# 24 instead of 14 zero products in TensorE's warm-up

### Which function is being tuned?

```python
x = L0_attn_x
x = x + _L0_attn_ref(_layernorm(x), ...)  # 16 heads of 8, window of 128, latent attention, gate
x = x + _L0_ffn_ref(_layernorm(x), ...)   # mixture of 8 experts, top 2
x = x + _L1_attn_ref(_layernorm(x), ...)  # state-space layer, 64 states
x = x + _L1_ffn_ref(_layernorm(x), ...)   # two layers: window-64 attention and gated MLP
```

### What was edited?

The constant `WARM_UP` goes from 14 to 24. Nothing else is different: the ten additional products are the same instruction, at the same place in TensorE's order, ahead of the wait for the group "first".

```diff
-WARM_UP = 14
+WARM_UP = 24
```

### Where does the old version spend its time?

The page is one execution under the profiler, slowest core; times in us unless marked ns, Lnnn a source line. Parts: engine busy times, 40 slices in busy tenths (PEclk is TensorE's granted clock), DMA queues, the critical chain, the costliest instruction groups (busy, mean ns, idle before and its releaser), DMA issues. The chain is left out here.

```text
span 353.2 us, 5194 instructions; the slowest of 8 cores (344.9 to 353.2 us)
## 1 busy us (share of the span) xinstructions
PE 278.3 (79%) x1685; PEld 199.9 (57%) x1685; DVE 203.3 (58%) x599; ACT 155.7 (44%) x437; POOL 150.7 (43%) x241
## 2 busy tenths in 40 slices
PE   6888689998999986999688877058669787678655
PEld 2444466766678865884577743035448664457533
DVE  2388943476547543767975516935962436953221
ACT  1345355443544342445367154045453753534422
POOL 2898764623364576574536312302330605202220
PEclk9699555556899998999999969758957999656976
DMA  4389851000000000000100002000100002000000
GB/s 120 53 264 335 289 123 27 0 2 0 0 2 4 0 1 2 0 0 3 30 1 2 2 0 59 1 0 0 31 3 0 2 3 59 1 0 15 3 0 15
DMA packets 10699, 12.79 MB, mean 36 GB/s; under 512 B 4464, under 2 KB 8624, under 8 KB 10288
## 3 DMA queue, kind: packets, MB, share of 16 engines
q1 hardware_dynamic: 10672, 12.47, 12.4%
HBM read 10.63 MB, written 0.26 MB: 31 GB/s over the span
## 5 line engine op out<-in xcount | busy, mean ns | idle before, releaser
L585 POOL TENSOR_TENSOR low<-low,wqk 128x256 f32<-128x256 f32 (+1 forms) x48 | 34.7, 730 | 31.7 <-DVE low L1536 23.5
L614 POOL TENSOR_TENSOR qr<-rope_a,rope_b 128x512 f32<-128x512 f32 x16 | 20.3, 1266 | 44.2 <-DVE ss L1724 44.2
L621 POOL TENSOR_TENSOR rings<-rings,wmax 128x512 f32<-128x512 f32 x16 | 16.7, 1045 | 47.8 <-DVE wmax L1757 47.6
L1536 DVE SCALAR_TENSOR_TENSOR low<-low,ps 128x256 f32<-128x256 f32 (+1 forms) x48 | 19.8, 417 | 28.9 <-ACT wqk L732 28.7
L731 ACT ACTIVATE low<-ps 128x256 f32<-128x256 f32 (+1 forms) x48 | 18.4, 383 | 40.6 <-PE ps L1020 27.0
L1019 PE MATMUL ps<-xt,gate_w 128*128 128x256 f32 (+1 forms) x96 | 31.1, 407 | 6.2 <-DVE low L1536 6.1
L503 POOL TENSOR_TENSOR rings<-rings,key_before 128x512 f32<-128x512 f32 x16 | 20.3, 1270 | 25.8 <-ACT rings L696 23.6
L1314 PE MATMUL ps<-ident,qr 128*128 128x128 f32 x64 | 15.2, 384 | 19.1 <-DVE qr L1735 10.7
L1020 PE MATMUL ps<-xt,up_w 128*128 128x256 f32 (+1 forms) x96 | 29.9, 395 | 0.0
L823 ACT ACTIVATE rings<-ps,wmax 128x128 f32<-128x128 f32 x64 | 22.6, 369 | 15.7 <-DVE wmax L1750 15.7
L1032 PE MATMUL ps<-down_w,low 128*128 128x128 f32 (+1 forms) x192 | 29.1, 285 | 0.5 <-POOL low L585 0.5
(11 more groups left out here) (256 smaller groups left out, 636.4 us busy)
## 6 DMA issues: line engine op xcount, KB each, us to landing
down_w<-in_down_w SPq DMA_DIRECT2D x1, 1536.0 KB, 18.0
wqkv<-in_wqkv SPq DMA_DIRECT2D x2, 768.0 KB, 13.3
vte<-vt SPq DMA_DIRECT2D x12, 128.0 KB, 2.3
gate_w<-in_gate_w SPq DMA_DIRECT2D x1, 1408.0 KB, 12.9
up_w<-in_up_w SPq DMA_DIRECT2D x1, 1408.0 KB, 16.5
w<-in_w SPq DMA_DIRECT2D x2, 341.0 KB, 8.9
wqk<-in_wqk SPq DMA_DIRECT2D x1, 512.0 KB, 5.1
wo<-in_wo SPq DMA_DIRECT2D x2, 256.0 KB, 13.6
```

Of the source, the lines that this page charges most:

```text
L585: G.tensor_tensor(hid[0:n, k % 2, :], sil[0:n, k % 2, :], up[0:n, k % 2, :], ALU.mult).then_inc(m_hid, 1)
L614: G.tensor_tensor(qr[:, u, :], rope_a[u % 2][:], rope_b[u % 2][:], ALU.add).then_inc(d["rot"], 1)
L1536: V.scalar_tensor_tensor(sil[0:n, k % 2, :], sil[0:n, k % 2, :], 1.0, ps[0:n, k % 2, 0:TH], ALU.add, ALU.mult).then_inc(m_silu, 1)
```

### How fast was the old version?

| what | before |
|---|---|
| time, median of 3 runs | 355.25 us (355.06 to 355.87) |
| span of the profiled execution, slowest core (core 1) | 353.2 us |
| spans of cores 0 to 7 | 348.0, 353.2, 352.7, 347.3, 347.9, 344.9, 349.8, 345.2 us |
| mean granted TensorE clock of cores 0 to 7 | 0.825, 0.818, 0.813, 0.842, 0.825, 0.856, 0.819, 0.856 |
| busy share of the span, core 1 | PE 79%, DVE 58%, ACT 44%, POOL 43% |

### What was expected?

The prediction took only loads and TensorE's clock to bound the kernel where the change acts. From 355.25 us it subtracted 0.9 us let through behind the attention loads and 2.6 us indirect, giving 351.7 us, between 347.5 and 355.8 us.

### Did it help?

Run time went down by 1.2%.

| | kernel before | kernel with 24 products |
|---|---|---|
| first series, median of 5 | 355.06 us (355.02 to 355.87) | 356.86 us (349.56 to 358.25) |
| ratio of the first series | | 0.9883, 95% interval 0.9848 to 0.9918 |
| second series | 355.63 us, median of 25 (354.37 to 371.11) | 356.04 us, median of 10 (353.28 to 370.48) |
| executions that the second ratio uses | 18 of 25, 354.37 to 358.39 us | 8 of 10, 353.28 to 358.34 us |
| ratio of the second series | | 0.9996, 95% interval 0.9955 to 1.0037 |

The account below looks back on a forecast made before the run.

Parts of the forecast that it names:

- Filling idle time: Ahead of the first loads on the slowest core: ten more products take 2.0 us, end at 8.9 us and delay nothing.
- The clock in the projections: After the warm-up: bridging the gap leaves the clock at 2.4 GHz, some 2.5 us less for the projections.
- Most of it is lost again, since TensorE waits for the attention loads until 23.61 us: Behind the projections: the wait for attention loads takes back most of the gain; only VectorE's backlog behind it shrinks, 0.9 us.
- The term of 0.9 us: What the prediction let through of the faster projections and transposes, past the wait for the attention loads: 0.9 us.
- The indirect term of 2.6 us: Whole span: late cores become like early-clock ones, 344.9 against 352.7 us; a third of 7.8 us is counted, 2.6 us.
- The way to the other side: Attention stretch: clock falls earlier or warm-up outlasts loads, 0.50 for some 5 us longer, 357.5 us; chance of slower 0.16.

### Why was the prediction right and wrong?

**The main cause.** Ten more zero products keep TensorE's clock up between the warm-up and the eight projections, and shorten these from 9.98 to 7.52 us on the core that was slowest. What that wins is lost again because VectorE's work behind the value projection is then done before the last attention load (`row_gr`) has landed on some cores, TensorE stands idle for longer, and its clock falls in that new gap. With 24 products and the attention loads given the queue to themselves the kernel took 350.3 us (349.85 to 350.95; ratio 0.9833, interval 0.9764 to 0.9902); with 24 products alone, in the same series, 356.04 us, with 353.28 us the lowest of ten (ratio 0.9996, interval 0.9955 to 1.0037). With 14 products the same hold of the loads left 355.31 us (ratio 0.9972, interval 0.9941 to 1.0003), against 355.63 us of the kernel before. Neither part is worth much alone; together they are worth 5.3 us.

**Filling idle time: right.** The prediction had the ten products take 2.0 us and end before the first loads. On the slowest core the last ten of the 24 took 2.3 us (5.82 to 8.16 us), and the warm-up ended 0.40 us before the loads. On four of the eight cores it left no idle time at all. The two where it ended last, at 9.45 and 9.56 us, reached the first latent product 0.8 and 0.9 us later than core 3, where the projections took as long, and still had spans of only 341.8 and 344.9 us.

**The clock in the projections: right for most cores.** Predicted was 2.5 us less for the projections; 9.98 to 7.52 us is 2.5 us. But "should leave the clock at 2.4 GHz" held on 6 of 8 cores in two profiled executions of 24 products, and on 4 of 8 with the loads held. The others fell to 0.50 at about 11 us and took 9.0 to 9.2 us. With 14 products only one core of 16 kept the clock. The prediction took the gap for closed by 2.0 us of products; on the 16 cores that kept the clock the idle time ahead of the first loads was at most 0.45 us, on the eight that lost it 0.47 to 0.91 us. This goes together and is not shown to be the cause, since one core with 14 products kept the clock behind 2.33 us of idle time. That it is the clock, and not the number or order of the instructions, was shown by ten products on a 32x32 corner of the array: TensorE was busy for 3.00 of 3.00 us from 6 to 9 us, the clock was 0.50 from 11 to 14 us all the same, and the time was 356.01 us (ratio 1.0024, interval 0.9995 to 1.0053). The Trainium skill, "TensorE: Matmul & The Clock Gate", section "What's actually happening", states that the low clock is the default and activity releases it, and that the monitor runs freely and does not start anew with the kernel. By that rule the same warm-up should end differently from core to core; the traces agree, with 24 products taking 6.65 to 8.27 us on the eight cores of one execution, as the distance between two products fell from 0.43 to 0.22 us at 4.4 us on one core and at 7.2 us on another. The granted clock does not show this: it reads 1.00 from the start on both, at either pace.

**"Most of it is lost again, since TensorE waits for the attention loads until 23.61 us": wrong, and the step that failed.** The idle 1.66 us ahead of the first latent product (the pooled `x` against `rk_w`, the first that needs an attention weight) was put down to the load of `row_gr`. On seven of the eight cores before, that product stood 2.69 to 2.72 us behind the value projection, whatever the load did, and the idle time carries no releaser at all on most of them. It was VectorE's chain: the last splits, then the pooling of `x`, which only then begins. On the slowest core before, VectorE's rows are:

```profile
20.20 2.47 DVE L1570 SCALAR_TENSOR_TENSOR qk<-ps,bqk,low 128x512 fp32r<-128x512 f32 x3 [0.31 <-ACT low L677]
22.59 0.68 DVE L1390 TENSOR_REDUCE pool_t<-xt 128x64 f32<-128x512 f32 x1
23.29 0.22 DVE L1391 COPY pool_t<-pool_t 128x64 f32<-128x64 f32 x1
```

The chain ends at 23.51 us and the product starts 0.10 us later, at 23.61; on all seven cores this distance is 0.10 or 0.11 us. The load, issued at 13.05 us, had landed after 9.8 us, at 22.85 us. Only on the eighth core (23.05 us) was it the last to come. In the kernel after, on the core of 354.8 us, VectorE's timeline shows that chain end well before the load:

```profile
17.94 1.61 DVE L1570 SCALAR_TENSOR_TENSOR qk<-ps,bqk,low 128x512 fp32r<-128x512 f32 x2 [0.31 <-ACT low L677]
19.47 0.68 DVE L1390 TENSOR_REDUCE pool_t<-xt 128x64 f32<-128x512 f32 x1
20.18 0.20 DVE L1391 COPY pool_t<-pool_t 128x64 f32<-128x64 f32 x1
22.11 0.17 DVE L1580 TENSOR_SCALAR qk<-never 1x16 fp32r<-1x16 f32 x1 [1.73 <-DMA row_gr<-in_gr]
```

So the load was no wall at 23.6 us. In the kernel before it landed anywhere from 3.6 to 9.9 us after its issue at 13.1 us, at 16.6 to 23.0 us, hidden behind a chain that was slow because the clock was low. Where it is early, the whole gain goes through: core 3 began its latent product at 20.39 instead of 23.55 us, 3.2 us and not 0.9. Where it is late, it is now the last to come: on the core of 354.8 us the latent product still comes 1.5 us earlier (22.13 instead of 23.61 us), but the query product behind it comes 1.9 us later (29.51 instead of 27.60 us), since the clock has fallen. The term of 0.9 us was too small for one kind of core and had the wrong sign for the other.

**The indirect term of 2.6 us: right in kind.** The prediction took a third of 7.8 us because cores with an early clock were faster throughout. Over 48 profiled cores, projections of 9.8 to 10.4 us go with spans of 352.9 us in the mean, 9.0 to 9.5 us with 347.0, and 7.5 us with 344.4: 2.5 us more or less in the head are 8.5 us at the end. This is an association; no run held the later clock fixed. Where the slowest core is of the first kind before and of the second after, 5.9 us are won, and the kernel with 24 products and held loads won 5.3.

**The way to the other side: it happened, but the load starts it.** The prediction named as its strongest risk that the clock falls in the attention stretch, at 0.50 for some 5 us longer, and gave 357.5 us for it (half of 5 us on 355.25 would be 357.75). That is what happens on the late cores. With 24 products on the slowest core of the second series (span 355.3 us) TensorE was idle for 3.67 us until `row_gr`, the clock was 0.50 from 22 to 30 us, and the next block of work took 7.38 us instead of 3.99. The Trainium skill, "TensorE: Matmul & The Clock Gate", section "HAM oscillation — how this bites in real kernels", describes this pattern, a wait for a DMA between matmuls after which the next ones start at the low clock; the trace agrees. On all seven cores that were late in the two profiled executions with 24 products the next block took 5.66 to 7.38 us. How late they were does not set the price: one with 0.3 us more than the usual wait paid 2.6 us in that block, and the one with the longest wait of all, 6.67 us, had a span of only 348.9 us. A late load is not the only way there either, as one core with the corner products lost its clock at 22 us with its load in time, and two late cores whose projections had run at the low clock (waits of 1.93 and 2.39 us) kept it. What else decides it stays open.

**The sum.** 351.7 us was forecast, and the range was 347.5 to 355.8 us. Of the fifteen executions with 24 products alone five lie in it (349.56, 352.48, 353.28, 354.81 and 355.74 us), and the medians, 356.86 us of five and 356.04 us of ten, lie outside. That the first ratio, 0.9883, comes near the forecast is luck: it rests on two executions below 353 us, and none of the ten later ones was that fast. The forecast describes the kernel with punctual loads, which took 350.3 us once they were held apart. It gave the loads no part in the risk, and they decide whether the change is worth 1.4% or nothing.

### What carries over to other kernels?

When a stage gets faster, list everything that it waited for and that used to arrive earlier than needed: a load that landed 0.8 to 5.1 us before it was needed on seven cores does not land at a fixed time, and its spread becomes the kernel's. A gap that is new on TensorE can cost its length and then the low clock behind it (2.0 and 3.4 us on one core here), so close it together with the one that the warm-up bridges. Before a wait is charged to the releaser that the profile names, compare the cores: where the distance between two products is 2.69 to 2.72 us on seven of eight while the load lands anywhere over 5 us, look for a chain of instructions.

### What did the runs show of the hardware?

- Ten products on a 32x32 corner of the array keep TensorE as busy as ten full ones at the fast pace (2.34 us both) but let the clock fall on six of eight cores; with full products it fell on eight of 24 in the three profiled executions with 24 of them.
- In the warm-up the products start 0.43 us apart and later 0.22 us apart, while the profile's granted clock reads 1.00 throughout. In the first microseconds of these traces the pace of the matmuls shows the clock, and PEclk does not.
- A load of 4 KB landed between 3.6 and 13.8 us after its issue over the four profiled executions in which three loads of 1.4 to 1.5 MB were issued within 2 us behind it, and between 3.6 and 7.5 us over the two in which they were held back until it had landed. So a small load came later where large ones were issued behind it; by what mechanism, no run here shows.
- Eight cores that run the same program on the same weights differ by up to 9.7 us in where `row_gr` lands (17.2 to 26.9 us in the first profile after, by issue and time to landing), with no difference between their instructions.
